# Attention and quantized layer on eight cores: output bank read behind the scaled sum, output stored from yy, residual load ahead of the store, combined weight's spills issued later

### What is the reference?

```python
x = x + _layernorm(_L0_attn_ref(_layernorm(x), WQ, WK, WV))      # x: 16 x 2048 x 1024, f32
x = x + _layernorm(_L0_ffn_ref(_layernorm(x), w_int8, weight_scale, bias))

# _L0_attn_ref: one head of width 1024, causal
q, k, v = x @ WQ.T, x @ WK.T, x @ WV.T
masked = where(tril(q @ k.T * SCALE) == 0, -inf, ...)
out = softmax(masked) @ v

# _L0_ffn_ref
x_q = activation_quant(simple_rms_norm(x))      # each row rounded to 8 bits by its largest value
out = x_q @ (w_int8 * weight_scale).T + bias
```

### What was edited?

Buffers: GpSimd's addition now writes yy instead of xc, the store reads yy, and the residual load of tile i + 2 is issued right after the addition, ahead of the store. VectorE's next write of yy waits for the store. Order on VectorE: ep_d comes right behind ep_b (for tiles of one piece behind row_max), ep_e behind ep_bs, and ep_c later; the score pieces of larger tiles are read in one run. Order on ScalarE: finish comes ahead of stat_3. Start: the two spills of H are issued later on SyncE's queue.

```diff
-    o_out = [nc.alloc_semaphore(f"o_out{i}") for i in range(2)]
+    o_out = nc.alloc_semaphore("o_out")
 ...  sync(): load_h, load_wv of the next sequence wait for g_o and o_out in exchange
-                if slot:
-                    SY.wait_ge(o_out[slot - 1], 16 * s * NCH // 2)
+                SY.wait_ge(g_o, s * NCH)
...
-                SY.wait_ge(g_o, s * NCH)
+                SY.wait_ge(o_out, 16 * s * NCH)
 ...  sync(): start
         stage_wv(2)
-        spill_h(0)
         transpose(0, 0, 1)
...
         transpose(0, 0, 3)
+        spill_h(0)
         spill_wv(3)
...
         spill(0, 0, 3)
-        spill_h(1)
         spill_wv(5)
         stage_wv(7)
         spill_wv(6)
         spill_wv(7)
+        spill_h(1)
 ...  pool()
                 G.wait_ge(a_z, t + 1)
-                G.tensor_tensor(xc[i % 2], xc[i % 2], yy, ALU.add).then_inc(g_o, 1)
+                G.tensor_tensor(yy, xc[i % 2], yy, ALU.add).then_inc(g_o, 1)
                 G.wait_ge(g_o, t + 1)
+                if i + 2 < NCH:
+                    load_xr(s, i + 2)
                 G.dma_start(out=out_d[s, TAU[i] * 128:(TAU[i] + 1) * 128, :],
-                            in_=xc[i % 2]).then_inc(o_out[i % 2], 16)
-                if i + 2 < NCH:
-                    G.wait_ge(o_out[i % 2], 16 * (t // 2 + 1))
-                    load_xr(s, i + 2)
+                            in_=yy).then_inc(o_out, 16)
 ...  act()
                     probabilities(s, i + 1)
+                if 0 <= i - 2 < NCH:
+                    finish(s, i - 2)
                 if 0 <= i - 1 < NCH:
                     stat_3(s, i - 1)
-                if K == 2:
+                if K > 1:
                     probabilities(s, i + 1)
...
-                if 0 <= i - 2 < NCH:
-                    finish(s, i - 2)
-                if K >= 3:
-                    probabilities(s, i + 1)
 ...  dve(), ep_d
-                V.wait_ge(g_o, t)
+                V.wait_ge(o_out, 16 * t)
 ...  dve(), step i of the attention stage, behind ep_a, ep_b (and score_out, row_max where K == 1)
+                if e2:
+                    ep_d(s, i - 2)
+                if K == 1:
+                    p_lo(s, i + 1)
                 if e1:
                     ep_bs(s, i - 1)
-                if K == 1:
-                    p_lo(s, i + 1)
-                    if e2:
-                        ep_d(s, i - 2)
-                        ep_e(s, i - 2)
-                    if e1:
-                        ep_c(s, i - 1)
-                elif K:
+                if e2:
+                    ep_e(s, i - 2)
+                if K > 1:
                     score_out(s, i + 1, 0)
                     if e1:
                         ep_c(s, i - 1)
-                    score_out(s, i + 1, 1)
-                    if e2 and K > 2:
-                        ep_d(s, i - 2)
-                    if K > 3:
-                        score_out(s, i + 1, 2)
-                    if e2 and K > 2:
-                        ep_e(s, i - 2)
-                    if K > 2:
-                        score_out(s, i + 1, K - 1)
+                    for k in range(1, K):
+                        score_out(s, i + 1, k)
                     row_max(s, i + 1)
...
-                    if e2 and K == 2:
-                        ep_d(s, i - 2)
                     p_lo(s, i + 1)
-                    if e2 and K == 2:
-                        ep_e(s, i - 2)
...
                 elif nxt and i == NCH:
-                    ep_d(s, i - 2)
                     kg_step(s + 1, 0, 0)
-                    ep_e(s, i - 2)
                     ep_c(s, i - 1)
                     kg_step(s + 1, 0, 1)
                     kg_step(s + 1, 0, 2)
-                else:
-                    if e1:
-                        ep_c(s, i - 1)
-                    if e2:
-                        ep_d(s, i - 2)
-                        ep_e(s, i - 2)
+                elif e1:
+                    ep_c(s, i - 1)
```

More of the change, by code:

```diff
@@ L342, in load_h @@
             elif s:
-                slot = h_slot[s, n]
                 wait_full(SY, "AV", s - 1, NCH - 1, 1)
-                if slot:
-                    SY.wait_ge(o_out[slot - 1], 16 * s * NCH // 2)
+                SY.wait_ge(g_o, s * NCH)
             ld(hs[h_slot[s, n]].rearrange("p a f c -> p (a f c)"), h_d[n % EC],
@@ L604, in pool @@
                 G.wait_ge(a_z, t + 1)
-                G.tensor_tensor(xc[i % 2], xc[i % 2], yy, ALU.add).then_inc(g_o, 1)
+                G.tensor_tensor(yy, xc[i % 2], yy, ALU.add).then_inc(g_o, 1)
                 G.wait_ge(g_o, t + 1)
+                if i + 2 < NCH:
+                    load_xr(s, i + 2)
                 G.dma_start(out=out_d[s, TAU[i] * 128:(TAU[i] + 1) * 128, :],
-                            in_=xc[i % 2]).then_inc(o_out[i % 2], 16)
-                if i + 2 < NCH:
-                    G.wait_ge(o_out[i % 2], 16 * (t // 2 + 1))
-                    load_xr(s, i + 2)
+                            in_=yy).then_inc(o_out, 16)
         SYN = nc.gpsimd
-        for b in range(2):
-            SYN.wait_ge(o_out[b], 16 * NSEQ * NCH // 2)
+        SYN.wait_ge(o_out, 16 * NSEQ * NCH)
     def pe():
```

### What does the profiler show before the change?

One profiled execution on the slowest core, in us unless ns is written; L12 is line 12 of the kernel. 1 busy time (PEld: TensorE's weight loads), 2 busy tenths in 40 slices (PEclk: granted clock), 3 DMA queues, 4 the chain that ended last, 5 costly groups with the idle time before them and its releaser, 6 DMA issues.

```text
span 1728.6 us, 21551 instructions; the slowest of 8 cores (1711.8 to 1728.6 us)
## 1 busy us (share of the span) xinstructions
PE 1597.2 (92%) x7552; PEld 735.4 (43%) x7552; DVE 711.4 (41%) x1478; ACT 374.5 (22%) x697; POOL 136.9 (8%) x125
## 2 busy tenths in 40 slices
PE   7989999999999999899558999999999999999972
PEld 3434444444444444344223444444444444444430
DVE  4432222210245656555545222221125565565654
ACT  4433132210202212121322322221110221212211
POOL 0000000000101111010121000000010110101102
PEclk9999999999999999999779999999999999999986
DMA  8597565633425242345462646572342433334221
GB/s 254 151 283 213 158 189 159 180 106 122 127 56 115 66 105 59 101 92 151 121 176 80 166 127 174 155 186 83 123 138 49 108 93 79 81 84 112 75 61 61
DMA packets 230249, 216.88 MB, mean 125 GB/s; under 512 B 177792, under 2 KB 177792, under 8 KB 230144
## 3 DMA queue, kind: packets, MB, share of 16 engines
q1 hardware_dynamic: 220928, 181.96, 39.9%
q0 software_dynamic: 9216, 33.56, 6.0%
HBM read 130.55 MB, written 41.94 MB: 100 GB/s over the span
## 4 chain that ended last, share of the span: by engine, by line
PE 62%; DMA 13%; DVE 11%; issue 7%; ACT 3%; POOL 3%; SPq 0%; DVEq 0%; ACTq 0%; POOLq 0%
PE ps L670 6%; PE ps L671 6%; PE ps L672 6%; PE ps L654 6%; PE ps L655 6%; PE ps L656 6%; DMA xc<-x 5%; DMA out<-xc 4%; PE ps L690 4%; PE ps L688 4%; PE ps L689 4%; PE ps L710 3%; PE ps L712 3%; PE ps L711 3%; POOL xc L605 3%
## 5 line engine op out<-in xcount | busy, mean ns | idle before, releaser
L688 PE MATMUL ps<-kgh,qb 128*128 128x512 bf16 (+3 forms) x640 | 220.0, 348 | 8.4 <-DVE row L992 8.4
L689 PE MATMUL ps<-kgl,qb 128*128 128x512 bf16 (+3 forms) x640 | 219.8, 348 | 0.0
L690 PE MATMUL ps<-kgh,qb 128*128 128x512 bf16 (+3 forms) x640 | 219.6, 348 | 0.0
L710 PE MATMUL ps<-vh,pt 128*128 128x512 bf16 x544 | 207.5, 381 | 8.9 <-DMA pt<-pp 8.9
L724 PE MATMUL ps<-wfb,qt 128*128 128x512 bf16 x512 | 134.5, 423 | 82.4 <-DMA qt<-qn 62.5
L712 PE MATMUL ps<-vh,pt 128*128 128x512 bf16 x544 | 207.5, 382 | 0.0
L711 PE MATMUL ps<-vl,pt 128*128 128x512 bf16 x544 | 207.5, 381 | 0.0
L670 PE MATMUL ps<-wvs,lt 128*128 128x512 bf16 x448 | 169.8, 379 | 1.0 <-DMA wvs<-wv_s 1.0
L671 PE MATMUL ps<-wvs,lt 128*128 128x512 bf16 x448 | 169.8, 379 | 0.0
L672 PE MATMUL ps<-wvs,lt 128*128 128x512 bf16 x448 | 169.8, 379 | 0.0
L963 DVE TENSOR_TENSOR kgl<-ps,kgh 128x512 bf16<-128x512 f32 x64 | 44.1, 691 | 238.6 <-ACT kgh L814 238.6
(11 more groups left out here) (116 smaller groups left out, 2018.8 us busy)
## 6 DMA issues: line engine op xcount, KB each, us to landing
wvs<-wv_s SPq DMA_DIRECT2D x128, 256.0 KB, 3.1
hs<-h_s SPq DMA_DIRECT2D x40, 512.0 KB, 4.0
xc<-x POOLq DMA_DIRECT2D x32, 512.0 KB, 4.9
qb<-q_s SPq DMA_DIRECT2D x32, 512.0 KB, 4.8
out<-xc POOLq DMA_DIRECT2D x32, 512.0 KB, 3.4
xin<-x SPq DMA_DIRECT2D x28, 512.0 KB, 5.0
q_s<-lt SPq DMA_DIRECT2D x28, 512.0 KB, 4.1
wst<-wq SPq DMA_DIRECT2D x8, 512.0 KB, 5.4
```

Source lines behind the costliest of these rows:

```text
L688: T.matmul(ps[:, 0:w], q[:, 0, j], kgh[:, r], start=(j == 0), stop=False)
L689: T.matmul(ps[:, 0:w], q[:, 0, j], kgl[:, r], start=False, stop=False)
L690: t = T.matmul(ps[:, 0:w], q[:, 1, j], kgh[:, r], start=False, stop=(j == EC - 1 and k + 1 < len(ws)))
L710: T.matmul(ps, hi, vh[:, o], start=(b == 0), stop=False)
```

### What were the times without the change?

| | |
|---|---|
| median of 3 runs | 1727.25 us (1725.87 to 1955.73) |
| profiled execution, its own time | 1731.33 us |
| its span on the slowest core | 1728.6 us (cores 1711.8 to 1728.6) |
| TensorE busy (PE) | 1597.2 us, 92% of the span |
| VectorE busy (DVE) | 711.4 us, 41% |
| ScalarE busy (ACT) | 374.5 us, 22% |
| GpSimd busy (POOL) | 136.9 us, 8% |
| chain that ended last | PE 62%, DMA 13%, DVE 11%, issue 7% |
| residual load (xc<-x), issue to landing | 4.9 us median, 32 times |
| output store (out<-xc), issue to landing | 3.4 us median, 32 times |

### What was predicted before the run?

The prediction took TensorE's waits on a ring of other engines in the attention stages as the bound; 28 us at the first sequence's end, 15 at the end and 5 from the clock made 48: 1727 - 48 = 1679 us, range 1655 to 1708.

### What happened to the run time?

New time over old: 0.9751, so faster.

The changed kernel took 1686.87 us in the median of 5 runs (lowest 1685.68) against 1727.25 us; the ratio is 0.9751, with a 95% interval of 0.9733 to 0.977. The ratio leaves out one slow run of each kernel (1955.73 and 1825.22 us), and the two medians alone give 0.9766, inside the interval. 1679 us (1655 to 1708) had been forecast.

The account below looks back on a forecast made before the run.

Parts of the forecast that it names:

- the middle: Middle of the two attention stages: TensorE taken as nearly full there, so no gain was counted.
- the ring: Attention stages, residual load through store to next load: one round of 26.0 us would fall to about 16 to 18 us.
- VectorE's own work: Per tile in the attention stages: estimated at 22 us, level with TensorE's after the change.
- The strongest rival: VectorE's output read delays score banks or quantization 1.5 us per tile, ending at 1727 us; within 2% 0.21, slower 0.04.
- The store: End of each tile's round: its 3.5 us would leave the 26.0 us ring.
- the hold of yy: Store now holds yy in the attention stages, but has most of a round to land; no cost counted.
- The first sequence's end: Window 760:1000: 28 of TensorE's 46.6 us idle would go; the rest stays, as quantization still follows the last products.
- the end of the second sequence: Last 128 us, where TensorE idles 42.6 us: only 15 us back, since the last tile's chain is serial.
- the bank read ahead of the last quantization: Last tile's chain: the output read, now ahead of its quantization, would add some 7 us.
- The clock: TensorE's granted clock, 0.90 where the idle stretches go: would give back about 5 us.
- The spills: Later weight spills, where TensorE is busy throughout: counted as 0.

### Why was the prediction right in its direction, and which step missed?

The kernel became 2.5% faster (1727.25 to 1686.87 us, ratio 0.9751, 0.9733 to 0.977). The main cause is the new order of work on VectorE and ScalarE: the dense result of the tile before is now read out of its bank right behind the scaled sum, ahead of the quantization. With this order alone the kernel took 1674.35 us, 53 us less than before. The rest of the change, taken on top of it, costs 12.5 us (9 us by the ratios), about 9 us of it because the residual load and the output store now go out together and slow the transpose on which TensorE waits.

Below, tiles are counted from 0 to 31 over both sequences, and a stretch such as "tiles 12 to 15" runs from the start of one tile's dense products to the start of the other's, in medians of the 8 cores.

The round. The prediction said that outside the middle of the stages TensorE is held up by a ring of other engines (residual load, scaled sum, quantization, bank read, ScalarE, GpSimd's addition, store, next load) that took 26.0 us and would take 16 to 18 us. That held: in the traces' medians the ring, from the scaled sum to the landing of the next residual load, fell from 27.2 to 16.0 us, while a tile takes 24.8 us with the order alone (298.0 us for 12 tiles). Either way of shortening the ring helped, with 29 us for store and load exchanged alone and 53 us for the order alone, and VectorE's wait for residual rows fell from 148.4 us to 46.7 and 47.3 us. The order counts for more because it takes more out: from the start of the scaled sum to the end of GpSimd's addition it takes 10.2 us in place of 17.5, with the bank read beginning 1.3 us behind the start of the scaled sum and not 9.2, and the ring falls to 19.0 us; the store's part alone only brings it to 24.9 us. VectorE's own work, which the prediction put at 22 us per tile, level with TensorE's, was less: it was busy for 61% of the window 480 to 760 us (169.9 of 280 us), some 15 us per tile. What each piece of the new order brings by itself (bank read, score reads in one run, ScalarE's normalization earlier) was not run. The strongest rival was that the bank read ahead of the score reads holds score banks or quantization back by 1.5 us per tile. The score banks were not held back: TensorE no longer waited for the scores' row at all (8.4 us before). The quantization was, in places: the bank read, which stands ahead of it, waited 31.3 us in 13 waits for the dense products (5.9 us in 2 before), but only 16.3 us in 5 with the load behind the store, and neither ate the gain.

The store. The prediction took the 3.5 us of the store out of the ring and counted the hold of yy as free. The hold is free as far as the total shows: VectorE waited 2.5 us for it in all, and a kernel that held yy until load and store had both landed, one after the other, took 1676.67 us, no longer than one with the old sequence of transfers (1678.05 us). By the same two runs the 3.5 us bring nothing once the order has changed. What was not counted is the company: load and store under way at once, 1 MB, make the store, and with the new order the transpose, slower. The store's landing went from 3.4 to 5.8 us, the transpose of the quantized row from 3.1 to 5.9 us; with the store's part alone the store took 5.8 us too, but only 6 of 32 transposes ran beside load and store (median 6.0 us), where 26 do in the whole change (6.0 us), so their median stayed at 3.1. With the load put back behind the store the kernel took 1678.05 us (ratio 0.9698, 0.9675 to 0.9721) and the transposes 3.1 us, and TensorE's wait for them was 62.0 us where the whole change has 71.0. So the store's part as written costs about 9 us on top of the order. The Trainium skill, in "Trainium Kernel Development and Optimization", section "Key Constraints", says that DMAs issued from the Sync, Scalar and GpSimd queues all run on the same 16 engines and interleave; by that, the trace agrees: the transposes are issued from another queue than load and store, and still land 2.8 us later in their company.

The first sequence's end, the step that failed. The prediction said that of 46.6 us of TensorE's idle time in the window 760 to 1000 us about 28 would go. There 39.1 us stayed, and tiles 12 to 15 became only 7.1 us shorter (105.7 to 98.6 us). The store's part alone brought those three tiles to 91.8 us and the order alone to 102.9, so neither reached what held them. GpSimd runs its program in order, and the subtractions for the next sequence, which wait for ScalarE's normalized blocks, stand ahead of its additions. It waited for those blocks 64.5 us in the kernel after (44.0 before); a finished yy lay 16 us, the residual load went out that much later, and VectorE's scaled sum waited 16.7 us. That load also fell among the next sequence's transfers and landed after 13.3 us, where with the subtractions behind it took 4.9 us (medians of the cores); that it was slow because of them is read from the coincidence alone. With the subtractions behind addition, load and store, the kernel took 1658.42 us (ratio 0.9607, 0.9591 to 0.9623), 28 us less than the whole change, and tiles 12 to 15 took 72.5 us, so this place holds 33 us against the kernel before. The prediction had read the wait's releaser, the residual load, and had not asked what stood ahead of that load in GpSimd's program.

The second sequence and the middle. The prediction gave 15 us to the end of the second sequence and nothing to the middle. Measured were 22.2 us over its attention stage and 13.0 us in tiles 0 to 12 of the first. The last wait for a transposed row fell from 18.5 to 14.0 us (medians of the cores). The prediction let the bank read ahead of the last quantization cost some 7 us. From the start of the last tile's scaled sum to the end of its quantization it took 18.6 us and not 8.1, so 10.4 us more, 6.0 of them a wait of the read for the dense products; with the order alone, where the transposes are not slow, it took 12.4 us and that wait was nothing in the median (medians of the cores). The last tile's old order was not tried alone. The middle counted because the ring was not only slow at the ends: in the window 480 to 760 us TensorE was busy 6.5 us longer after.

The clock. The prediction gave 5 us to it; it was 13.3 us of TensorE's busy time (1597.2 to 1583.9 us for the same products), as fewer idle stretches left fewer spells at the lower of the two clock levels: summed over the trace of the median core, 82 us and not 108 us at 1.2 GHz. In the profiled cores TensorE was busy 55.2 us at that level before and 32.5 us after, which makes up 11 of the 13.3 us. This time is part of the stage figures given here and does not come on top of them. The Trainium skill, in "TensorE: Matmul & The Clock Gate", Part 1, calls it the default that the array is throttled and says that activity releases it; the trace agrees, for the dense products behind the two long waits (15.1 and 20.4 us) took 6.0 and 5.4 us where those behind none took 3.6; in the profiled core the first of them began at 852.3 us, and the granted clock from 841 to 857 us was 0.50.

The spills. The prediction counted 0 for the later spills of the combined weight at the start of the kernel, since TensorE was busy throughout there. They cost up to 2.8 us: the first token group's products begin 2.4 us earlier, but the first value stage takes 45.8 us and not 41.4, and the attention stage begins 2.7 us later (medians of the cores). With the spills back at their old places the first value stage took 41.4 us, but the total (1684.94 us, ratio 0.9757, 0.9739 to 0.9775) can't be told from that of the whole change, so for the total this stays open.

The sum: 28 + 15 + 5 = 48 us were forecast and 40 measured. Of the 28 us, 8.7 came (tiles 12 to 16); the middle and the second sequence brought 13.0 + 22.2 us, the clock's part included, and 2.8 us were lost before tile 0. That the total came within 8 us of the sum is in part luck: 19 us too much at the first sequence's end stand against 13 us in the middle that had been counted as nothing and 7 us too little for the second sequence.

That the collision accounts for all of the 12.5 us isn't shown: about 9 us go with the sequence of the transfers (by the ratios the two are equal, 0.9699 with the order alone and 0.9698 with the load behind the store), and what is left is of the size of the spills' 2.8 us and of the scatter between runs.

### What carries over to other kernels?

When a wait names a DMA as its releaser, look at what kept the DMA from being issued: the issuing engine's program order can hold it behind work for a later stage, and a faster ring gives little at that place until that work stands behind (28 us here). A transfer moved earlier lands in other company; compare the landing times of the transfers on the critical path, not only of the moved one, and try sending two large transfers one after the other if a short one that is awaited falls among them. Where one change has several parts that shorten the same round, time each alone: here one part alone was better than the whole.

### What did the hardware show?

A transpose of 128 x 1024 bf16 by DMA landed 3.1 us after its issue where the store went first and the load behind its landing, 4.1 us where the load went first and the store behind its landing, and 5.9 us where both went together just ahead of it (medians of 32, load and store of 512 KB each). Where both went together with the old order of work, 6 of 32 transposes ran beside them and took 6.0 us in the median, the others 3.1.

In the kernel after, three of VectorE's 32 subtractions dd<-xc took 2.92 us where the others took 0.75. The timelines of VectorE and GpSimd show one of them:

```profile
725.27 2.92 DVE L1050 TENSOR_SCALAR dd<-xc,stc 128x1024 f32<-128x1024 f32 x1
```

```profile
725.30 2.34 POOL L603 TENSOR_TENSOR yy<-xc,yy 128x1024 f32<-128x1024 f32 x1 [17.32 <-ACT yy L850]
```

All three began 0.03 us ahead of an addition of GpSimd; this one ended 0.55 us behind it. Where VectorE began 0.10 to 0.24 us ahead (three tiles), it took 0.75 us and GpSimd's addition 2.72 to 2.86 us, not 2.34. In the kernel before and with the order alone none took longer than 0.81 us. The Trainium skill, in "SBUF — State Buffer", section "SBUF: two separate sides", says that VectorE and GpSimd share a port pair as an exclusive lock, which whichever starts first gets for the whole instruction while the other is blocked. The trace agrees that one is held until the other is through; but with 0.03 us between the two records it was the one that began later that went first, so there the order of the records does not tell who has the lock.
